# Pair slots of a vision-transformer tower: two norms' roots in one pass, residual sums moved behind the pairs, short TensorE passes moved apart

### What is the reference?

```python
h = tok_ref(x)                                    # shifted patches and wavelet details, embedded
h = h + attn_ref(layernorm(h))                    # windowed attention at four scales
xin = layernorm(h)                                # third stage, per image
xn = layernorm(xin, norm1_w, norm1_b)
q, k, v = split(xn @ qkv_w.T + qkv_b)             # 12 heads of 16
o = softmax(q @ k.T * hd ** -0.5) @ v
x = xin + (o @ proj_w.T + proj_b)
xn2 = layernorm(x, norm2_w, norm2_b)
top_vals, top_idx = top_k(xn2 @ w_gate, 2)        # 2 of 8 experts
gates = softmax(top_vals)
moe = sum over the two: gate * (gelu(xn2 @ W1[e] + b1[e]) @ W2[e] + b2[e])
out = h + x + moe
```

### What was edited?

In the pair slots:

- GpSimd computes the roots of norm1 (lag 0) and of norm2 (lag 4) in one pass over two columns, at the head of the slot, and stores scale and shift of norm2 per pair in `rn`. Its two passes that multiplied and shifted `xn` by norm2's weights are gone: the gate path applies them in ScalarE's copy out of PSUM, the expert path in the copy of the transposed rows (`xsT`). The scatter is at lag 8.
- The 32 residual sums of 128x192 become four of 128x1536 behind all pair slots.
- VectorE's `bn_aggr` of norm1 stands ahead of the score passes; the rank work is at lag 7 and stands in the middle of the slot.
- TensorE's output of the attention goes to another PSUM bank (`pp`, bank 1); the passes of rank, gate and projection stand at other places of the slot.
- ScalarE fills `xsrc` at lag 7 from `x2` with `rn`.

In the expert slots ScalarE's copy of the next tile stands between the third and the fourth GELU, in two halves.

```diff
-                g.tensor_tensor(st[:, 2:3], st[:, 1:2], eps, ALU.add)
+                pool.wait_ge(self.a_T, a[0])
+                pool.wait_ge(self.a_var, a[0] + 1)
+            if c:
+                pool.wait_ge(self.c_var, c[0] + 1)
+            if a or c:
+                lo, n = (0 if a else 1), (2 if a and c else 1)
+                r = st[:, 4 + lo:4 + lo + n]
+                g.tensor_tensor(r, st[:, 1 + 2 * lo:2 + 2 * lo + 2 * (n - 1):2], self.const[:, C_EPS:C_EPS + n], ALU.add)
                 pool.drain()
-                g.tensor_tensor(st[:, 2:3], st[:, 2:3], mhalf, ALU.pow)
+                g.tensor_tensor(r, r, self.const[:, C_NH:C_NH + n], ALU.pow)
                 pool.drain()
-                g.tensor_tensor(st[:, 3:4], st[:, 1:2], st[:, 2:3], ALU.mult)
+            if a:
+                g.tensor_tensor(st[:, 6:7], st[:, 1:2], st[:, 4:5], ALU.mult)
                 pool.drain()
-                g.tensor_tensor(st[:, 3:4], st[:, 3:4], st[:, 2:3], ALU.mult)
+                g.tensor_tensor(st[:, 6:7], st[:, 6:7], st[:, 4:5], ALU.mult)
                 pool.drain()
-                g.tensor_tensor(st[:, 3:4], st[:, 3:4], eps, ALU.add)
+                g.tensor_tensor(st[:, 6:7], st[:, 6:7], eps, ALU.add)
                 pool.drain()
-                g.tensor_tensor(st[:, 3:4], st[:, 3:4], mhalf, ALU.pow).then_inc(self.a_r, 1)
-            if b:
-                pool.wait_ge(self.c_x, b[0] + 1)
-                g.tensor_tensor(self.xn[:, b[1]], self.xn[:, b[1]], self.n2[:, 0], ALU.mult)
+                g.tensor_tensor(st[:, 6:7], st[:, 6:7], mhalf, ALU.pow).then_inc(self.a_r, 1)
+            if c:
+                g.tensor_copy(st[:, 8:9], st[:, 5:6])
+                g.tensor_scalar(st[:, 9:10], st[:, 2:3], st[:, 5:6], -1.0, ALU.mult, ALU.mult)
+                pool.drain()
+                g.tensor_copy(self.rn[:, bass.ds(c[0], 1), :].rearrange("p o k -> p (o k)"), st[:, 8:10]).then_inc(self.c_r, 1)
             if d:
                 i, u, _ = d
-                pool.wait_ge(self.d_src, i + 2)
+                pool.wait_ge(self.d_src, i + 1)
                 pool.wait_ge(self.d_dst, i + 1)
                 g.tensor_copy(self.xsrc[:, u, :, D:DX], self.const[:, C_ROW:C_ROW + 2 * NP].rearrange("p (i k) -> p i k", k=2)[:, bass.ds(i, 1), :].rearrange("p o k -> p k o"))
-            pool.drain()
-            if d:
+                pool.drain()
                 for k in range(2):
                     g.indirect_dma_start(self.xs_d[:, :], bass.IndirectOffsetOnAxis(ap=self.dst[:, u, k:k + 1], axis=0),
                                          self.xsrc[:, u, k], None, bounds_check=E * R - 1, oob_is_err=False).then_inc(self.scat[u], 16)
-            if b:
-                g.tensor_tensor(self.xn[:, b[1]], self.xn[:, b[1]], self.n2[:, 1], ALU.add).then_inc(self.c_xn, 1)
-            if c:
-                i = c[0]
-                pool.wait_ge(self.c_var, i + 1)
-                g.tensor_tensor(st[:, 8:9], st[:, 7:8], eps, ALU.add)
...
-                g.tensor_tensor(st[:, 8:9], st[:, 8:9], mhalf, ALU.pow)
-                pool.drain()
-                g.tensor_scalar(st[:, 9:10], st[:, 6:7], st[:, 8:9], -1.0, ALU.mult, ALU.mult).then_inc(self.c_r, 1)
-                rows = [t[:, bass.ds(i, 1), :].rearrange("p o d -> p (o d)") for t in (self.hall, self.x2)]
-                g.tensor_tensor(rows[0], rows[0], rows[1], ALU.add).then_inc(self.res_set, 1)
-        run_slots(pool, NP, 8, slot)
+            pool.drain()
+        run_slots(pool, NP, 9, slot)
+        for n in range(0, NP, 8):
+            g.tensor_tensor(self.hall[:, n:n + 8], self.hall[:, n:n + 8], self.x2[:, n:n + 8], ALU.add).then_inc(self.res_set, 1)
...
+            n0, n1, n2, n3, n6, n7 = (item(lag) and item(lag)[0] for lag in (0, 1, 2, 3, 6, 7))
...
+            if n0 is not None:
+                v.bn_aggr(st[:, 0:2], self.bn[:, 0]).then_inc(self.a_var, 1)
...
-            if n0 is not None:
-                v.bn_aggr(st[:, 0:2], self.bn[:, 0]).then_inc(self.a_var, 1)
...
+            if n7 is not None:
+                u, h = item(7)[1:]
+                dve.wait_ge(self.d_rank, n7 + 1)
+                t = self.t8
...
+            dve.drain()
+            if n7 is not None:
+                v.tensor_reduce(self.df[:], t[:, 1:3], X, ALU.add)
+            if n6 is not None:
+                v.tensor_tensor(self.oh[:], const[:, C_EI:C_EI + E].unsqueeze(1).to_broadcast([P, 2, E]),
+                                self.idx[:].unsqueeze(2).to_broadcast([P, 2, E]), ALU.is_equal)
...
+            if n7 is not None:
+                dve.wait_ge(self.scat[u], 32 * h)
+                v.tensor_scalar(self.dst[:, u], self.df[:], const[:, C_VAL + 1:C_VAL + 2], None, ALU.add).then_inc(self.d_dst, 1)
+            if n6 is not None:
+                v.tensor_tensor(self.ohs[:], self.oh[:, 0], self.oh[:, 1], ALU.add).then_inc(self.d_oh, 1)
             if n3 is not None:
                 dve.wait_ge(self.c_r, n3)
                 dve.wait_ge(self.c_proj, n3 + 1)
                 v.tensor_tensor(row(x2, n3), row(x2, n3), pe1[:, 2, 256:256 + D], ALU.add)
-            dve.drain()
-            if n6 is not None:
...
+                dve.drain()
...
-                v.tensor_tensor(self.ohs[:], self.oh[:, 0], self.oh[:, 1], ALU.add).then_inc(self.d_oh, 1)
...
-                v.bn_aggr(st[:, 6:8], self.bn[:, 1]).then_inc(self.c_var, 1)
-            o = pe1[:, 0, 0:AH * (AHD + 1)].rearrange("p (h d) -> p h d", h=AH)
+                dve.drain()
+                v.bn_aggr(st[:, 2:4], self.bn[:, 1]).then_inc(self.c_var, 1)
+            o = pp[:, 1, 256:256 + AH * (AHD + 1)].rearrange("p (h d) -> p h d", h=AH)
             if n2 is not None:
...
-            if n6 is not None:
-                dve.wait_ge(self.d_rank, n6 + 1)
...
+            if n2 is not None:
+                act.wait_ge(self.b_sub, n2 + 1)
+                f(self.pm[:, :, 0:T], self.pm[:, :, 0:T], ACT.Exp, scale=AHD ** -0.5).then_inc(self.b_ex, 1)
...
+                for h in range(2):
+                    last = f(self.xnT2[0:H2, h], pe1[0:H2, 3, h * P:(h + 1) * P], ACT.Identity, bias=colg[:, h, 6:7], scale=colg[:, h, 5:6])
+                last.then_inc(self.d_out, 1)
             if n3 is not None:
                 act.wait_ge(self.c_T, n3 + 1)
...
                 act.wait_ge(self.a_x, n0 + 1)
-                f(self.xh2[:], self.x2[:, bass.ds(n0, 1), :].rearrange("p o d -> p (o d)"), ACT.Copy, scale=self.st[:, 3:4]).then_inc(self.a_xh, 1)
+                f(self.xh2[:], self.x2[:, bass.ds(n0, 1), :].rearrange("p o d -> p (o d)"), ACT.Copy, scale=self.st[:, 6:7]).then_inc(self.a_xh, 1)
+            if n4 is not None:
+                act.wait_ge(self.c_r, n4 + 1)
+                f(self.xn[:, item(4)[1]], row(self.x2, n4), ACT.Identity, bias=col(n4, 1), scale=col(n4, 0)).then_inc(self.c_x, 1)
+            if n0 is not None:
...
-            if n5 is not None:
-                u = item(5)[1]
-                act.wait_ge(self.c_xn, n5 + 1)
-                act.wait_ge(self.scat[u], 32 * item(5)[2])
...
+            if n7 is not None:
+                u, h = item(7)[1:]
+                act.wait_ge(self.scat[u], 32 * h)
+                f(self.xsrc[:, u, :, 0:D], self.x2[:, bass.ds(n7, 1), :].to_broadcast([P, 2, D]), ACT.Identity, bias=col(n7, 1), scale=col(n7, 0)).then_inc(self.d_src, 1)
         run_slots(act, NP, 8, slot)
...
-            f(self.xsT[:], pt1[:, u, 0:2 * ROWS].rearrange("p (h n) -> p h n", h=2), ACT.Copy).then_inc(self.e_xT, 1)
-
-        def hidden(item):
+            for h in range(2):
+                last = f(self.xsT[:, h], pt1[:, u, h * ROWS:(h + 1) * ROWS], ACT.Identity, bias=self.n2[:, h, 1:2], scale=self.n2[:, h, 0:1])
+            last.then_inc(self.e_xT, 1)
+
+        def hidden(item, part):
             if not (b := item(2)):
                 return
...
+            for c in range(3 * part, 3 * part + 3):
                 last = f(self.hT[:, u, c], pe1[:, 2 * u + c % 2, (c // 2) * ROWS:(c // 2 + 1) * ROWS], ACT.Gelu, bias=self.b1[:, u, c:c + 1])
-                if c % 3 == 2:
-                    last.then_inc(self.e_g, 1)
+            last.then_inc(self.e_g, 1)
 
         def both(item):
-            hidden(item)
+            hidden(item, 0)
             expert(item)
+            hidden(item, 1)
...
                 pe.wait_ge(self.a_q, n2 + 1)
                 pe.wait_ge(self.a_k, n2 + 1)
-                pe.wait_ge(self.b_on, n2)
                 for m in range(2):
...
+            if n7 is not None:
+                pe.wait_ge(self.d_oh, n7 + 1)
+                pe.wait_ge(self.d_dst, n7)
+
+                mm(pt1[:, 1, 0:E], self.ones[:], self.acc[:], start=True, stop=False)
+                mm(pt1[:, 1, 0:E], const[:, C_TRI:C_TRI + P], self.ohs[:], start=False, stop=True).then_inc(self.d_rank, 1)
+            if n1 is not None:
...
+                if not isinstance(n1, int) or n1 > 1:
+                    pe.wait_ge(self.b_on, n1 - 1)
...
```

(157 more changed lines are left out.)

18 lines of the change are left out of this document (3 added, 15 removed).

### What did one profiled run look like?

The page is one execution under the profiler, slowest core; times in us unless marked ns, Lnnn a source line. Parts: engine busy times, 40 slices in busy tenths (PEclk is TensorE's granted clock), DMA queues, the critical chain, the costliest instruction groups (busy, mean ns, idle before and its releaser), DMA issues.

```text
span 1157.1 us, 24046 instructions
## 1 busy us (share of the span) xinstructions
PE 998.3 (86%) x6992; PEld 854.6 (74%) x6993; DVE 636.4 (55%) x1649; ACT 466.9 (40%) x1172; POOL 565.4 (49%) x1094
## 2 busy tenths in 40 slices
PE   7899999999997987599888888888349999999960
PEld 4789889889975654488677776766339999999950
DVE  7477585575437787466667666665412222222216
ACT  1234323233213444345565555555114444444424
POOL 2578586676421223414666666666504444434330
PEclk9989999999988998799899999998569999999985
DMA  8564662470103300306200000000011111111118
GB/s 356 205 266 189 225 275 95 190 306 34 39 11 62 63 1 0 58 1 266 105 13 16 16 16 16 16 16 19 26 48 38 41 43 43 36 43 42 44 35 253
DMA packets 41701, 103.09 MB, mean 89 GB/s; under 512 B 7046, under 2 KB 28656, under 8 KB 38837
## 3 DMA queue, kind: packets, MB, share of 16 engines
q1 hardware_dynamic: 30085, 88.86, 22.1%
q0 software_dynamic: 5760, 9.68, 2.5%
q10 hardware_dynamic: 5808, 3.96, 1.1%
HBM read 86.30 MB, written 18.32 MB: 90 GB/s over the span
## 4 chain that ended last, share of the span: by engine, by line
PE 35%; POOLq 22%; issue 21%; POOL 7%; DVE 6%; DMA 4%; ACT 2%; DVEq 1%; SPq 1%; ACTq 0%
PE pe L1631 16%; POOLq L561 6%; POOLq L537 4%; PE pe L1640 4%; POOLq L526 2%; DMA x<-yy_d 2%; POOL xn L532 1%; POOLq L539 1%; POOLq L510 1%; POOLq L551 1%; POOL xs_d L529 1%; DVE sc L316 1%; PE pe L183 1%; DMA raw<-in_xw 1%; PE pe L184 1%
## 5 line engine op out<-in xcount | busy, mean ns | idle before, releaser
L1631 PE MATMUL pe<-wm,xm 128*128 128x193 f32 x1008 | 174.1, 331 | 1.7 <-issue 1.7
L1631 PEld LDWEIGHTS pe<-wm,xm 128*128 128x128 f32 x1008 | 168.0, 192 | 6.4 <-issue 6.4
L844 ACT ACTIVATE hT<-pe,eb 128x128 f32<-128x128 f32 x336 | 92.8, 375 | 147.6 <-PE pe L970 147.5
L983 PE MATMUL pp<-w2s,hT 128*128 x672 | 118.5, 326 | 0.0
L983 PEld LDWEIGHTS pp<-w2s,hT 128*128 128x128 f32 x672 | 107.9, 190 | 0.2
L967 PE MATMUL pe<-xsT,ew 128*128 128x128 f32 x672 | 89.4, 284 | 3.3 <-ACT xsT L834 3.3
L967 PEld LDWEIGHTS pe<-xsT,ew 128*128 128x128 f32 x672 | 81.1, 195 | 8.6 <-ACT xsT L834 4.1
L759 DVE TENSOR_TENSOR ys<-pp,b2s 128x192 f32<-128x192 f32 x56 | 20.0, 358 | 121.4 <-PE pp L983 118.5
L529 POOL DMA_INDIRECT xs_d<-xsrc,dst x64 | 65.6, 1025 | 41.7 <-issue 41.7
L557 POOL DMA_INDIRECT yy_d<-ys,yix x56 | 57.2, 1022 | 46.5 <-issue 46.5
L1355 POOL TENSOR_TENSOR sqs<-sqs,sqt 128x448 f32<-128x448 f32 x56 | 67.5, 1205 | 8.0
(11 more groups left out here) (267 smaller groups left out, 2220.3 us busy)
## 6 DMA issues: line engine op xcount, KB each, us to landing
xm<-in_xm SPq DMA_DIRECT2D x7, 2688.0 KB, 14.0
raw<-in_xwa SPq DMA_DIRECT2D x7, 1792.0 KB, 7.2
raw<-in_xwb SPq DMA_DIRECT2D x7, 1536.0 KB, 11.4
x<-in_x SPq DMA_DIRECT2D x4, 1536.0 KB, 8.6
xs<-xs_d SPq DMA_DIRECT2D x56, 96.5 KB
x<-yy_d SPq DMA_DIRECT2D x8, 672.0 KB
w1s<-in_W SPq DMA_DIRECT2D x1, 4608.0 KB
w2s<-in_W SPq DMA_DIRECT2D x1, 4608.0 KB
```

The costliest lines, as they stand in the source:

```text
L844: last = f(self.hT[:, u, c], pe1[:, 2 * u + c % 2, (c // 2) * ROWS:(c // 2 + 1) * ROWS], ACT.Gelu, bias=self.b1[:, u, c:c + 1])
L983: last = mm(pp[:, u, 0:D], self.hT[:, u, n], self.w2s[:, bass.ds(e, 1), n * D:(n + 1) * D].rearrange("p o d -> p (o d)"), start=(n == 0), ...
L1631: mm(y[:, 0:D + 1], cell(q, c), wm[:, q, c], start=(q + c == 0), stop=(q == 3 and c == KC - 1))
```

### How fast was the old version?

| what | value |
|---|---|
| time, median of 3 | 1155.31 us |
| profiled execution, its own time | 1158.98 us |
| its span in the profile | 1157.1 us |
| TensorE busy (matmul) | 998.3 us, 86% |
| VectorE busy | 636.4 us, 55% |
| ScalarE busy | 466.9 us, 40% |
| GpSimd busy | 565.4 us, 49% |
| granted TensorE clock, mean | 0.927 |

### What happened to the run time?

Run time went down by 2.3%.

The changed kernel took 1126.93 us (median of 4 runs, 1125.2 to 1128.96), the kernel before 1153.54 us (4 runs, 1151.43 to 1155.31): a ratio of 0.9771, 95% interval 0.9743 to 0.9798. That is 26.6 us less, and faster.

What follows compares the result with a forecast made beforehand. GpSimd was taken to bound the pair slots, then TensorE once GpSimd is lightened, and TensorE the expert slots. Gains of 23 us in full slots and 3 us in filling and draining gave 1155 - 26 = 1129 us, range 1112 to 1148.

Steps and rivals of the forecast that it cites:

- Main cause: Pair slots: the chain of waits runs almost wholly through GpSimd, about 9.6 us a slot, and the change takes passes off it.
- 7.7 us for GpSimd ... Then TensorE sets the pace ... 8.7 us: Pair slots: GpSimd falls to 9.6 - 2.4 + 0.5 = 7.7 us; TensorE's 8.5 us plus seams then set 8.7 us.
- The pass that added the bias: GpSimd's pair slot: one of two passes over the normed rows, taken out, counted at 0.61 us.
- The residual sum: GpSimd's pair slot: the residual sum, taken out of the slot, counted at 0.59 us.
- the pass with norm2's weights: GpSimd's pair slot: the other pass over the normed rows, taken out, counted at 0.59 us.
- Joining the roots: GpSimd's pair slot: the separate second root goes, 0.57 us with a gap of about 0.1.
- the two copies and the drain: GpSimd's pair slot: two small column copies added, 0.2 us each, with a drain, 0.5 us in all.
- The full slots: Pair slots with the pipeline full: some 0.9 us less for each of about 26 slots, 23 us of gain.
- Filling and draining: First and last pair slots: a little gained from the scatter's extra slot, one light slot lost, 3 us gain in all.
- I count nothing: Four wide residual sums behind the pairs: about 4.7 us each, 19 us at most, counted as nothing since GpSimd stands idle.
- The split of the GELUs gives nothing beyond a microsecond of filling: Expert slots: TensorE is busy 40.00 of 40 us, so the split gains at most a microsecond.
- The other side: Pair slots become one ring of waits of 9.8 us, wide sums delay experts by 5 us: 1165 us; chance of slower 0.09.

### Why was the prediction right in the sum and wrong in its steps?

1. Main cause. The prediction said that GpSimd set the pair slot and that taking passes off it would bring most of the gain. GpSimd did set it, and its lighter slot is the largest part. The kernel before with its GELUs split took 1147.35 us. The same with norm2's weights and the residual sum also taken off GpSimd's slot, the order of all other engines left as it was and the four wide residual sums behind the pairs held back until VectorE had ended its chain there, took 1122.44 us: 24.9 us less, the slot down from 9.64 to 8.73 us. With one residual sum put back into the slot of the changed kernel, ahead of the scatters, it took 1137.26 us instead of 1126.93. In the changed kernel, though, the full slots are only some half of the gain: 16.7 of the 30.0 us between the two profiled executions. Another 8.0 us came while the pipeline fills and 3.4 us in the expert stage.

2. The step that failed: "7.7 us for GpSimd ... Then TensorE sets the pace ... 8.7 us". The slot is 9.02 us, and GpSimd still sets it: between 583 and 763 us TensorE was busy 163.0 of 180 us, 8.2 us a slot, at a granted clock of 1.00. Three terms were mis-sized. The pass that added the bias (0.61 us) stood in the wait behind the scatters, about 1.5 us long whatever is in it, and its removal freed nothing: a residual sum put at that place left the kernel at 1125.62 us. The residual sum, counted at 0.59 us, was worth 0.39 us by the starts, and cost 0.40 us when it was put back ahead of the scatters; the pass with norm2's weights was worth 0.53 us, nearly as counted. Joining the roots, counted as a gain of 0.2 us, was none. Beside the kernel with the roots apart and the same passes gone, the changed one saves 0.82 us behind the scatters (1.85 us from their end to the next slot, where it is 2.67), but pays 0.17 us in the head (a `pow` over two columns takes 0.73 us, over one 0.55) and 0.96 us for scale and shift, of which 0.26 us is the scaling operation that only moved there and 0.70 us are the two copies and the drain, estimated at 0.5 us. That makes 0.31 us more by these starts, and the slots were 8.73 and 9.02 us. The misses of 0.6, 0.1, 0.2 and 0.5 us add up: 7.7 becomes 9.1, where 9.02 was measured. That the joining accounts for the last of them is read from the starts and wasn't run by itself.

3. The full slots: 23 us forecast, 26 slots of 0.9 us. The profiled executions show 16.7 us from slot 8 to slot 31, of which some 2.6 us go with the low clock of that one execution of before (31.7 us against 29.1 us for slots 8 to 11 in the trace of the kernel before with its GELUs split, whose pair slots are the same).

4. Filling and draining: 3 us forecast, 9.7 us measured (8.0 - 1.7 + 3.4). From slot 0 to slot 8 all kernels with the new order of the other engines took 68.5 or 68.6 us, all with the old one 75.7 to 76.6, these with the lighter GpSimd slot or without it. So the 8 us come from the new order or from the joined roots, which the same kernels have. The changed kernel gives time back at the end, where the scatter at lag 8 adds a slot: from slot 31 to the last scatter it took 54.4 us, the kernel with the lighter GpSimd slot in the old order 43.1, partly regained in the next stretch (11.3 us against 15.2). Which of the moved operations does either wasn't tried.

5. "I count nothing" for the four wide sums holds in the changed kernel: they took 14.8 us there, and the first expert product came 11.3 us after the last scatter, no later than the 11.6 us with the sums back in the slots. But the reason given, that GpSimd stands idle, was not the one that matters. The sums must not meet VectorE's chain of small operations behind the pairs. Where they did, with the lighter slot in the old order, one product of VectorE lasted 14.30 us instead of 0.62 and the first expert product came 29.4 us after the last scatter; with the sums held back until the chain was over it was 15.2 us. In the changed kernel the chain ended at 817.3 us, before the last scatter was even issued at 818.0 us, and the sums stand behind that scatter.

6. "The split of the GELUs gives nothing beyond a microsecond of filling", argued from TensorE busy 40.00 of 40 us, is wrong. The split alone, in the kernel before, took the expert stage from 263.3 to 259.4 us and the kernel from 1152.06 to 1147.35 us. And the change needs it: norm2's weights make the copy of the next tile's rows two operations (0.84 us where one took 0.42), and with the GELUs in one piece the changed kernel took 1151.88 us, no faster than before, with 286.8 us in the expert stage. A busy share of 100% can't decide this, since matmul ends are modelled: a tile took 4.59 us before and 4.53 us after, both shown as fully busy.

7. The other side, a ring of waits through TensorE, VectorE and ScalarE at 9.8 us a slot, did not come about. That 1126.93 us lies so near the 1129 us forecast is luck in part: a smaller gain in the full slots and larger ones in the filling and in the experts, misses that cancel.

### What carries over to other kernels?

Before an operation is taken off the engine that sets the pace, look whether it stands in the shadow of a fixed wait: behind the scatters it cost nothing, ahead of them 0.40 us a slot, so moving it there is as good as removing it. Joining two small operations pays only if the handing over, the small copies with their drain, costs less than it saves; by the starts, it did not here. Work moved behind a loop can stop another engine there, and work handed to another stage (here a second copy operation for each tile) can cost there all that it gained, so sum up every stage and not only the one that is relieved.

### What did the runs show of the hardware?

- GpSimd's wide sums hold VectorE up. The product of 128x448 with both inputs in SBUF was recorded from 810.96 to 825.26 us; the four sums ran from 811.23 to 824.77 us. In the changed kernel a copy of 128x6 lasted 2.51 instead of 0.17 us while a sum ran:

```profile
821.74 11.37 POOL L541 TENSOR_TENSOR hall<-hall,x 128x1536 f32<-128x1536 f32 x3 [2.72 <-issue]
822.67 2.51 DVE L749 COPY eb<-b1s 128x6 f32 x1 [0.96 <-issue]
```

The Trainium skill, page "SBUF — State Buffer", section "Who interferes with whom", says that a VectorE instruction with two SBUF inputs contends with a GpSimd one that reads SBUF, that copies can too, and that whoever issues first holds the shared ports for the whole instruction. The copies agree: the first sum ran from 821.74 to 825.16 us, and the copy ended at 825.18. The product agrees in being held, and not in the length: its recorded start was 0.27 us ahead of the first sum, and it was held through four sums, not one. Which of the two was really first the trace leaves open, since the product's recorded start also lies ahead of the end of the operation before it (810.96 against 811.04 us).

- Behind two indirect scatters and a drain GpSimd's next operation starts 1.5 to 1.8 us after the second scatter's end, and 1.7 to 2.4 us where the next slot begins there, each with a pass of 0.6 us in the wait or without (600 to 750 us of the eight traces). Why it is that long no run here shows.
- A `pow` on GpSimd over 128x1 takes 0.55 us, over 128x2 0.73 us, an add on the same columns 0.19 us.
